# Another order of TensorE's and VectorE's work in the steps of a pipelined graph attention

### What does this kernel compute?

```python
# two graph layers over B=2 batches of 512 points, 32 channels; windows of K=10 points in 4 sorted orders
gf   = concat([centre, neighbour - centre])              # (B*N, 10, 256), 8 heads of 32
s    = einsum('bihd,bjhd->bhij', q, q) / sqrt(32)
out  = einsum('bhij,bjhd->bihd', softmax(s), q)          # attention inside each window of 10
h    = W_conv @ (out @ W_lin.T + b_lin)                  # 32 channels in layer 1, 64 in layer 2
feats = lrelu(instance_norm(h)).max over the 10 points
...
h3 = lrelu(instance_norm(W_conv3 @ [feats0, feats1, feats2]))   # then a dense FFN and a small expert layer
```

### What was edited?

TensorE's list: the scores go behind the second output block, and in the first layer behind the second value chunk too. In the second layer (`wide`: the piece of the values is one of the second layer's) the second value chunk goes behind the row maximum. VectorE's list: in the second layer the sums of a landed piece go between the first and the second transposition, and not behind the third. GpSimd's list: the second piece of each batch waits until VectorE has finished the first piece with its edges.

```diff
--- before.py
+++ after.py
@@ -510,6 +510,8 @@
                     spread_max(piece_at(t - 1))
                 for g in WINDOWS_AT[t]:
                     if g % PIECES:
+                        if g % PIECES == 1:
+                            pool.wait_ge(q_first_ready, g // PIECES + 1)
                         windows(g)
             for i, col in enumerate((11, 13, 1, 3)):
                 rstd(5 + i, (rst[:, col:col + 1], 1), T)
@@ -1121,6 +1123,7 @@
             for t in range(LAST_STEP + 1):
                 ahead, last, second, fourth = (piece_at(t + i) for i in (1, -1, -2, -4))
                 lb = TAIL_AT.index(t) if t in TAIL_AT else None
+                wide = second is not None and second >= B * PIECES
                 if t in TAIL_AT[:B]:
 
                     piece_tail(fourth)
@@ -1149,6 +1152,8 @@
                         turn_values(second, 0)
                         if lb == B:
                             tail(lb)
+                        elif wide and fourth is not None:
+                            piece_tail(fourth)
                         turn_values(second, 1)
                         if lb == B:
                             tail_mean(lb)
@@ -1156,7 +1161,7 @@
                         subtract(last)
                     if second is not None:
                         turn_values(second, 2)
-                    if fourth is not None and lb != B:
+                    if fourth is not None and lb != B and not wide:
                         piece_tail(fourth)
                 for g in WINDOWS_AT[t]:
                     if g % PIECES == 0 and g > PIECES:
@@ -1530,14 +1535,16 @@
                 urgent = feats and tail is not None
                 if t - 1 == FEATURES_AT[0]:
                     sort_features(1)
+                wide = second is not None and second >= B * PIECES
                 outputs(0)
                 values(0)
-                if now is not None and early(t):
-                    scores(now)
                 outputs(1)
                 if urgent:
                     average(tail, 0)
-                values(1)
+                if not wide or urgent:
+                    values(1)
+                if now is not None and early(t):
+                    scores(now)
                 if urgent:
                     average(tail, 1)
                     outputs(2)
@@ -1552,6 +1559,8 @@
                         row_max(last)
                     if tail == B:
                         average(tail, 0)
+                    if wide:
+                        values(1)
                     outputs(2)
                     values(2)
                     if tail == B:
```

### What does the profiler show before the change?

How to read it: one execution, slowest core, us unless ns; L and a number is a source line. 1 busy time by engine, 2 the same in 40 slices (tenths; PEclk the granted TensorE clock), 3 DMA queues, 4 the chain that set the end, 5 groups by cost and what they waited for, 6 DMA issues and landing times. The chain is left out here.

```text
span 371.8 us, 8322 instructions
## 1 busy us (share of the span) xinstructions
PE 258.2 (69%) x3432; PEld 144.3 (39%) x3436; DVE 258.9 (70%) x689; ACT 100.3 (27%) x201; POOL 85.6 (23%) x69
## 2 busy tenths in 40 slices
PE   0300678377678785957898878977886934999682
PEld 0300237133544442734554656645544214343140
DVE  5988996957667669486785498577888833486233
ACT  1000255333145332364432453433322000000000
POOL 9500670531144310154400162211100010000000
PEclk9999998698869887697895799898999655899967
DMA  6500000361007420023500097403400600000000
GB/s 205 222 1 0 0 1 4 31 69 15 4 10 80 44 25 2 4 24 37 59 2 3 2 371 86 51 2 103 176 2 2 255 21 0 0 2 0 0 0 14
DMA packets 74417, 17.90 MB, mean 48 GB/s; under 512 B 72710, under 2 KB 72902, under 8 KB 73740
## 3 DMA queue, kind: packets, MB, share of 16 engines
q1 hardware_dynamic: 73708, 13.77, 19.1%
q10 hardware_dynamic: 672, 3.60, 2.6%
HBM read 12.69 MB, written 0.13 MB: 34 GB/s over the span
## 5 line engine op out<-in xcount | busy, mean ns | idle before, releaser
L1453 PE MATMUL v_ps<-qc,wv 128*128 128x512 f16 (+2 forms) x216 | 59.7, 410 | 8.8 <-DVE vt L958 7.7
L958 DVE STREAM_TRANSPOSE vt<-v_ps 128x512 f32<-128x512 f32 (+2 forms) x72 | 44.7, 645 | 26.8 <-PE v_ps L1453 26.8
L491 POOL TENSOR_TENSOR md<-mx,cst 128x440 f32<-128x440 f32 (+1 forms) x16 | 19.1, 1196 | 106.7 <-DVE mx L971 106.7
L1479 PEld LDWEIGHTS z_ps<-px,vt 128*32 128x32 f32 (+1 forms) x1376 | 31.9, 133 | 22.9 <-issue 21.3
L394 POOL TENSOR_TENSOR qc<-fs,f 128x1320 f16<-128x1320 f32 (+1 forms) x12 | 34.0, 2836 | 28.2 <-ACT fs L565 14.9
L1479 PE MATMUL z_ps<-px,vt 128*32 128x30 f32 (+1 forms) x1376 | 37.2, 218 | 4.6 <-ACT gc L586 2.1
L630 ACT ACTIVATE px<-pn,cst 128x440 f32<-128x440 f32 (+1 forms) x48 | 27.9, 647 | 23.4 <-DVE pn L1011 23.4
L1417 PE MATMUL s_ps<-qc,qbd 128*128 128x30 f16 x688 | 20.1, 179 | 18.1 <-DVE mx L971 12.0
L1453 PEld LDWEIGHTS v_ps<-qc,wv 128*128 128x128 bf16 x216 | 18.8, 105 | 27.8 <-DVE vt L958 9.6
L1417 PEld LDWEIGHTS s_ps<-qc,qbd 128*128 128x128 f16 x688 | 19.4, 99 | 26.1 <-issue 25.3
L969 DVE SCALAR_TENSOR_TENSOR sc<-s_ps,cst,sc 128x440 f32<-128x440 f32 (+1 forms) x32 | 21.2, 663 | 2.6 <-ACT sc L604 1.3
(11 more groups left out here) (276 smaller groups left out, 427.2 us busy)
## 6 DMA issues: line engine op xcount, KB each, us to landing
qbd<-qc SPq DMA_DIRECT2D x36, 88.0 KB, 3.7
gate_sb<-in_gate SPq DMA_DIRECT2D x1, 2496.0 KB, 8.8
qbd<-in_up SPq DMA_DIRECT2D x1, 2496.0 KB, 9.0
vt<-in_ffn2a SPq DMA_DIRECT2D x1, 2304.0 KB, 8.2
oh<-in_fuse ACTq DMA_DIRECT2D x1, 1792.0 KB, 7.2
qbd<-qc SPq DMA_DIRECT2D x16, 80.0 KB, 3.3
oh<-in_moe ACTq DMA_DIRECT2D x1, 1024.0 KB, 9.6
upgate_sb<-in_upgate SPq DMA_DIRECT2D x1, 512.0 KB, 3.4
```

The source lines that it names most:

```text
L491: pool.tensor_tensor(view(md, 0, P, 0, [[K, n], [1, K]]), view(mx, 0, P, 0, [[1, n], [0, K]]), view(cst, 0, P, CONST_AT["i10"][0], [[0, n] ...
L958: v.transpose(view(vt, 0, P, at, [[oc, n], [1, SLOT]]), v_ps[:, (c % 2) * 512:(c % 2) * 512 + n * SLOT]).then_inc(vt_ready, 1)
L1453: last = mm(v_ps[:, (c % 2) * 512:(c % 2) * 512 + n * SLOT], wv[:, w:w + P], qc[:, o:o + n * SLOT], start=part == 0, stop=part == 2)
L1479: last = mm(z_ps[p0:p0 + oc, o:o + PB * K], w, px[:, a:a + PB * K], start=True, stop=True)
```

### How long did it take before?

| what | before |
| --- | --- |
| time, median of 3 (lowest to highest) | 371.27 us (371.24 to 373.17) |
| the profiled execution's own time | 373.57 us |
| its span | 371.8 us |
| granted TensorE clock, mean | 0.855 |
| TensorE matmul busy | 258.2 us (69%) |
| VectorE busy | 258.9 us (70%) |
| ScalarE busy | 100.3 us (27%) |
| GpSimd busy | 85.6 us (23%) |

### What was predicted before the run?

Where the change acts no engine was full: TensorE and VectorE wait for each other once per step. Gains of 7, 6 and 3 us less 4 us of losses make 12 us: 360 us, 8 times in 10 between 354.5 and 366.5.

### Faster or slower?

The kernel now needs 2.9% less time.

The changed kernel takes 359.4 us (median of 4, 357.32 to 361.76) against 372.22 us: a ratio of 0.9707, 95% interval 0.9634 to 0.9781, so 2.2 to 3.7% faster. The profiled execution took 357.32 us and has a span of 355.5 us. The two traces are 16.3 us apart, more than the medians' 12.8 us, because the profiled execution is the fastest of the four after the change, and that of before, with 373.57 us, lies at the upper end of its own (371.24 to 373.54 us in the timed ones). The four spans after were 355.5, 356.1, 359.2 and 360.0 us, at a mean granted TensorE clock of 0.887, 0.878, 0.874 and 0.875.

A forecast was written before the change was run, and what follows sets the result against it.

The forecast's parts named there:

- The main cause: Where the change acts: TensorE and VectorE wait for each other once per step, and ready work goes into these waits.
- the edges: VectorE's five edge operations, 2.64 us beside GpSimd's subtraction, under 1 us alone: 1.5 us gained in each of two feature steps.
- one of the two causes in the second layer: Second layer: TensorE's new order around the scores, and VectorE summing a landed piece while it would wait; about 6 us.
- First layer, 7 us forecast: First-layer steps 5, 6 and 9 give back about the wait, 2 us each, steps 3 and 4 about 1 us together.
- Second layer, 6 us forecast: Second-layer steps 13 to 15 and 10 give back 1.3 to 2.5 us each, about 6 us.
- TensorE would then set the length of these steps: Second-layer steps 13 to 15 and 10: once the waits are filled, TensorE sets their length; no separate size given.
- Losses, 4 us forecast: Steps without a wait left: step 12 slips about 1.9 us, step 16 loses 0.5 us, step 17 1.5 us.
- Step 16, forecast to lose 0.5 us: Second-layer step 16: loses 0.5 us to the average standing ahead of the values.

### Why was the prediction right?

Predicted were 360 us (354.5 to 366.5) and a gain of 12 us; measured were 359.4 us and 12.8 us. Steps below are the turns of the kernel's software pipeline, in which the four engines work on neighbouring pieces (2 to 9 mostly the first graph layer, 10 to 17 the second); a step's time is read from one traced execution of each kernel, from one row-sum product of TensorE to the next one's.

The main cause is the one forecast: TensorE and VectorE waited for each other once per step, TensorE ahead of the scores (1.76 us in a step of the first layer, 1.92 us in one of the second), VectorE for the value product behind them (2.46 and 1.57 us), and the change puts ready work into these waits. Two parts carry it. With TensorE's order changed in the first layer alone the kernel took 364.13 us against 372.85 us, 8.7 us less; with VectorE's sums of a landed piece moved alone, 367.57 us, 5.3 us less. Together that is 14.0 us, each part known to about 2.5 us either way, beside the 12.8 us of the whole. What the forecast lacked is TensorE's clock, which made a wait cost more than its length; it had wrong the edges, one of the two causes in the second layer, and steps 11 and 16.

Term by term:

- First layer, 7 us forecast: 8.7 us measured with that part alone. Steps 5, 6 and 9 gave 2.0, 2.3 and 1.6 us in the trace of the whole change, near the forecast of 2 us each; steps 3 and 4, where 1 us was expected, gave 0.2 us. But that a step gives back "about the wait" was only half the reason. When the wait was filled with idle products and the order left alone, step 6 fell from 9.39 to 7.91 us; the new order takes it to 7.08 us. So 1.5 us of its 2.3 us are TensorE's clock (granted 0.82 before, 1.00 with the products and with the change), and 0.8 us the order itself; in step 5 it is 1.1 and 0.9 us.
- Step 2 was not counted and gave 1.7 us (11.25 to 9.52 us). That is the clock of the traced execution, 0.85 before and 1.00 after, and not shown to be the order: a kernel with the same new order took 11.14 us there at 0.85, and one with the old order 9.87 us at 1.00.
- Second layer, 6 us forecast for steps 10 and 13 to 15: steps 13 to 15 gave 1.6, 1.4 and 3.4 us, step 10 lost 0.5 us, 5.9 us in all. The size is right, one of the two named causes is not needed. With TensorE's second-layer order undone and the sums left where the change put them, steps 13 to 16 take 11.32, 9.25, 9.38 and 10.31 us (in the whole change 11.31, 9.80, 9.71 and 10.50 us) and the kernel 360.99 us, a ratio to before of 0.9668 beside 0.9707. The sums' new place frees VectorE early enough that the scores no longer wait in their old place. Step 13's gain can be had from the clock: idle products alone bring it from 12.87 to 11.25 us, at 1.00 instead of 0.87.
- That TensorE would then set the length of these steps held: it is busy for 9.65 of step 15's 9.71 us.
- The edges, 3 us forecast for VectorE's five small operations at the edge of a batch, once GpSimd's subtraction waits for them: nothing. This step failed. The edges did fall from 2.64 to 0.45 us, as estimated, but GpSimd's subtraction, now begun behind them, holds VectorE's next two copies, 3.44 us instead of 1.07 us. Without GpSimd's wait the kernel took 359.77 us, the same.
- Losses, 4 us forecast where the moved sums delay what follows. Step 12 lost 1.6 us (forecast 1.9 us), step 17 lost 1.7 us (forecast 1.5 us); with the sums put back in their old place these were 0.5 and 0.4 us. Step 17's size is luck: without GpSimd's wait, with both engines' order in it as in the change, it took 18.49 us at a clock of 0.72 instead of 16.11 us at 0.89, and with the sums alone 18.12 us at 0.83. Step 16, forecast to lose 0.5 us, gained 2.2 us, because the sums of the piece before had stood in it.
- Step 11 was not forecast at all and gave 3.2 us. It needs the sums' new place: without them it took 24.10 us, with them alone 22.51 us. By their count, four operations of such a sum left it for step 10, and VectorE's work in it fell from 15.72 to 14.19 us. With TensorE's second-layer order undone it took 22.90 us at a clock of 0.70, no higher than the 0.72 before: so 1.6 us come without the clock, and the other 1.6 us go with its rise to 0.84 in the trace of the change.

So the sum was right partly by luck, with two errors that met: 3 us for the edges that did not come, and 5.9 us of steps 11 and 16 that were not counted (3.2 us, and 2.2 us instead of a loss of 0.5 us). The pair of traces, 16.3 us apart, shows this difference; the medians are 12.8 us apart. Left open is how these terms, and the clock's part in them, add up over the executions that were not traced: idle products gave 1.75 us of the kernel's median time (3.1 us by the ratio), but they did not keep the clock in every step and lengthened others.

### What carries over to other kernels?

Where two in-order engines wait for each other once per step, put ready work of either into the wait; undo the halves one by one afterwards, since one of them may do it all, as the sums did here in the second layer. Work put into a wait delays what follows it in the steps that have no wait: steps 12 and 17 paid 1.6 and 1.7 us, and an order that skips those steps would be the next thing to try; it was not run. Before an operation of GpSimd is moved out of the way of one operation of VectorE, look at what VectorE does next: here the copies were caught in place of the edges. Before a step's gain is put down to a change, compare its granted clock: step 2's 1.7 us went with the clock and not with the order.

### What did the runs show of the hardware?

A wait of one to two microseconds costs more than its length when TensorE's clock falls behind it. The timeline of TensorE in step 15 of the kernel before:

```profile
251.92 1.47 PE L1453 MATMUL v_ps<-qc,wv 128*128 128x512 f16 x6
255.31 1.15 PE L1417 MATMUL s_ps<-qc,qbd 128*128 128x30 f16 x40 [1.93 <-DVE mx L971]
...
257.67 2.74 PE L1453 MATMUL v_ps<-qc,wv 128*128 128x512 f16 x6
```

The products behind the 1.93 us wait take 2.74 us instead of 1.47 us, at a granted clock of 0.50 (257.67 to 260.20 us), 1.2 GHz instead of 2.4; the step's mean is 0.87. Step 14, with 1.92 us of the same wait, keeps 1.00, so the wait's length alone does not decide. Twenty idle products of 0.75 us in all, put into the waits of the kernel before, went with the full clock in steps 5, 6 and 13, and not in step 15. The Trainium skill, page "TensorE: Matmul & The Clock Gate", section "What's actually happening", says that the clock follows how busy the array has been recently; the trace agrees in the direction in steps 5 and 6, where the waits ahead of the scores fell from 1.76 and 1.33 us to 0.62 and 0.18 us and the clock rose from 0.82 to 1.00, and no run here shows what tells steps 14 and 15 apart. The clock also goes with the scatter of one and the same kernel: the changed one had a span of 355.5 us at 0.887 and 359.2 us at 0.874.

VectorE and GpSimd held each other for whole instructions. In the kernel without GpSimd's wait, GpSimd's subtraction took 3.86 us when it began with VectorE's own subtraction, and 2.51 us behind it in the changed one; five edge operations, of about 0.15 us each where nothing held them, took 2.64 us beside it, ending 0.3 us after it. In the changed kernel two 16-bit copies begun within 0.01 us of it took 3.44 us and ended 0.94 us after it, nearly their 1.07 us alone. The Trainium skill, page "SBUF — State Buffer", section "Who interferes with whom", says that a copy in a two-port mode, or a VectorE operation with two inputs in SBUF, cannot run beside a GpSimd instruction that reads SBUF, and that the later one is blocked until the first has ended. The trace agrees: with the wait the copies end at 207.99 us, GpSimd at 207.05 us; in which mode the copies ran, it does not show.
